# Interleaving the first row maxima with the modulation rows, and starting the second group's maxima ahead of the first scores

### What is the reference?

```python
mod = (_silu(L0_c) @ L0_wmod).reshape(L0_c.shape[0], 6, 1, -1)      # the same for L1_c, L1_wmod
sa, ca, ga, sb, cb, gb = (mod[:, 0], mod[:, 1], mod[:, 2], mod[:, 3], mod[:, 4], mod[:, 5])
ga = (2 * (ga >= 0) - 1) * jnp.maximum(jnp.abs(ga), 0.25)
h = _layernorm(x, axis=-1) * (1 + ca) + sa
...
scores = jnp.einsum('bhqd,bhkd->bhqk', q, k)        # 16 heads of 16
scores = jnp.where(causal[None, None], scores, NEG)
scores = (scores + bias[None]) / jnp.sqrt(jnp.float32(D))
w = jax.nn.softmax(scores, axis=-1)
ctx = jnp.einsum('bhqk,bhkd->bqhd', w, v).reshape(b, s, e)
```

### What was edited?

The first layer's modulation rows go to banks 2 and 3 and the second's to banks 4 to 6. On TensorE the first group's units use two banks, 0 and 1: eight units stand behind the first layer's rows, four behind each bank of the second layer's rows, twelve after that. The rows are turned after the maxima. VectorE takes its gate operations between the maxima, after units 6 and 20. For the first sequence, eleven of the second group's units stand ahead of the first head's scores, and the other 21 are spread over the next seven heads, three to each. TensorE's loop over sequences is rotated so that the first attention core stands outside of it.

```diff
--- before.py
+++ after.py
@@ -46,6 +46,8 @@
 
 
 V_AFTER = (1, 3, 4, 5)
+FIRST_UNITS = 8
+EARLY_UNITS = 11
 
 
 ROW = E + 2
@@ -265,7 +267,7 @@
 
         def mod_kinds(layer):
 
-            n, at = ((4, 0), (6, 1024))[layer]
+            n, at = ((4, 1024), (6, 2048))[layer]
             return ps_flat[0:B, at:at + n * E].rearrange("p (k e) -> p k e", e=E)
 
         mod_gates = [mod_kinds(0)[:, 0:4:3, :], mod_kinds(1)[:, 2:6:3, :]]
@@ -970,17 +972,19 @@
                 resid_of(0, i)
             for i in range(2):
                 v_out(0, i)
+            head_maxima(0, 0, (0, 1), 0, FIRST_UNITS - 2)
             dve.wait_ge(s["in_wo0"], 32)
             gate_rows(0)
             dve.wait_ge(s["rows_gate"], 1)
             v.scalar_tensor_tensor(out=mod_row[:, ROW_GABO, :], in0=mod_row[:, ROW_GATE0, :], scalar=4.0,
                                    in1=bo_bc[0:B, :], op0=ALU.mult, op1=ALU.mult).then_inc(s["rows_gate"], 1)
+            head_maxima(0, 0, (0, 1), FIRST_UNITS - 2, FIRST_UNITS + 12)
             gate_rows(1)
+            head_maxima(0, 0, (0, 1), FIRST_UNITS + 12, 32)
+            max_resid(0, 0)
             dve.wait_ge(s["modT_ps"], 2)
             mod_out(0, 6)
             mod_out(1, 0)
-            head_maxima(0, 0, (0, 1, 4, 5), 0, 32)
-            max_resid(0, 0)
             with dve.Fori(0, B - 1) as b:
                 a_core(b, True)
                 ln_stats(2 * b + 2, b * NT)
@@ -1337,13 +1341,15 @@
                 last.then_inc(s["modT_ps"], 1)
 
 
-            def mod_rows(layer):
+            def mod_rows(layer, between=None):
 
                 first = (2 * E, 0)[layer]
-                for bank in ((0, 1), (2, 3, 4))[layer]:
+                for i, bank in enumerate(((2, 3), (4, 5, 6))[layer]):
                     for c in range(KE):
                         last = mm(ps[0:B, bank, :], scT[:, layer, c, :], wmod[layer][:, c, first:first + 512],
                                   start=(c == 0), stop=(c == KE - 1))
+                        if between is not None and c == KE - 1:
+                            between(i)
                     first += 512
                 last.then_inc(s["rows_ps"], 1)
 
@@ -1433,12 +1439,19 @@
                         if between is not None:
                             between(i)
 
-                km_scores(0)
-                pe.wait_ge(s["a_vc"], 2 * b + 2)
-                pe.wait_ge(s["b_x"], NT * b + 1)
-                max_units(b, 1, (6, 7), 0, 4)
-                for h in range(1, HG):
-                    km_scores(h, lambda i, h=h: max_units(b, 1, (6, 7), 4 * h + i, 4 * h + i + 1))
+                if isinstance(b, int) and b == 0:
+                    max_units(b, 1, (6, 7), 0, EARLY_UNITS)
+                    km_scores(0)
+                    for h in range(1, HG):
+                        u = EARLY_UNITS + 3 * (h - 1)
+                        km_scores(h, lambda i, u=u: max_units(b, 1, (6, 7), u + min(i, 3), u + min(i + 1, 3)))
+                else:
+                    km_scores(0)
+                    pe.wait_ge(s["a_vc"], 2 * b + 2)
+                    pe.wait_ge(s["b_x"], NT * b + 1)
+                    max_units(b, 1, (6, 7), 0, 4)
+                    for h in range(1, HG):
+                        km_scores(h, lambda i, h=h: max_units(b, 1, (6, 7), 4 * h + i, 4 * h + i + 1))
                 turn_max(b, 1)
                 pv(0)
                 pv(1)
@@ -1504,27 +1517,27 @@
             project_v(0)
 
             pe.wait_ge(s["in_mod1"], 16)
-            pe.wait_ge(s["a_h"], KE)
+            pe.wait_ge(s["a_r1"], 2)
             mod_rows(0)
-            pe.wait_ge(s["a_r1"], 3)
-            pe.wait_ge(s["in_mod2"], 16)
-            mod_rows(1)
-            pe.wait_ge(s["rows_plain"], 4)
-            pe.wait_ge(s["a_vc"], 2)
-            turn_mod_rows()
             pe.wait_ge(s["in_const"], 16 * 6)
             pe.wait_ge(s["preset"], 3)
-            pe.wait_ge(s["rows_gate"], 3)
+            max_units(0, 0, (0, 1), 0, FIRST_UNITS)
             pe.wait_ge(s["a_r1"], 4)
-            max_units(0, 0, (0, 1, 4, 5), 0, 32)
+            pe.wait_ge(s["a_vc"], 2)
+            pe.wait_ge(s["in_mod2"], 16)
+            mod_rows(1, lambda i: max_units(0, 0, (0, 1), FIRST_UNITS + 4 * i, FIRST_UNITS + 4 * i + 4))
+            max_units(0, 0, (0, 1), FIRST_UNITS + 12, 32)
             turn_max(0, 0)
-            pe.wait_ge(s["a_r1"], 4)
+            pe.wait_ge(s["rows_plain"], 4)
+            turn_mod_rows()
             pe.wait_ge(s["modT_done"], 6)
             pe.wait_ge(s["in_wo0"], 32)
             pe.wait_ge(s["pre_pool"], 4)
-            with pe.Fori(0, B - 1) as b:
-                a_core(b, True)
+            a_core(0, True)
+            with pe.Fori(0, B - 2) as b:
                 b_all(b, True)
+                a_core(b + 1, True)
+            b_all(B - 2, True)
             a_core(B - 1, False)
             b_all(B - 1, False)
```

### What does the profiler show before the change?

How to read it: one execution, slowest core, us unless ns; L and a number is a source line. 1 busy time by engine, 2 the same in 40 slices (tenths; PEclk the granted TensorE clock), 3 DMA queues, 4 the chain that set the end, 5 groups by cost and what they waited for, 6 DMA issues and landing times.

```text
span 1087.0 us, 16459 instructions
## 1 busy us (share of the span) xinstructions
PE 981.9 (90%) x5744; PEld 676.1 (62%) x5745; DVE 547.9 (50%) x1422; ACT 374.1 (34%) x673; POOL 226.5 (21%) x200
## 2 busy tenths in 40 slices
PE   6779998899899975989899989989999999999996
PEld 4245575557455743767777777777777655566663
DVE  2663657364736463344755673674556454233332
ACT  2245313531353143334543552464354221111110
POOL 3042100210011000003402400430340005245552
PEclk9889899999999999889999999999999999999998
DMA  7980900090018001220000000000021572422220
GB/s 215 206 233 17 102 2 0 15 102 1 1 27 89 1 2 54 102 88 1 1 2 1 20 0 0 0 19 0 0 97 40 213 270 79 107 66 78 77 66 11
DMA packets 49332, 65.33 MB, mean 60 GB/s; under 512 B 11117, under 2 KB 41716, under 8 KB 48774
## 3 DMA queue, kind: packets, MB, share of 16 engines
q1 hardware_dynamic: 45212, 56.38, 22.4%
q0 software_dynamic: 4080, 8.42, 2.6%
HBM read 42.88 MB, written 11.87 MB: 50 GB/s over the span
## 4 chain that ended last, share of the span: by engine, by line
PE 73%; DVE 12%; issue 6%; ACT 5%; DMA 1%; POOL 1%; DVEq 0%; SPq 0%; POOLq 0%; ACTq 0%
PE ps L1311 14%; PE ps L1596 9%; PE ps L1324 8%; PE ps L1770 7%; PE ps L1686 5%; PE ps L1385 3%; PE ps L1787 3%; PE ps L1404 3%; DVE arena L930 3%; PE ps L1584 2%; PE ps L1651 2%; PE ps L1428 2%; PE ps L1284 2%; PE ps L1363 2%; ACT arena L717 2%
## 5 line engine op out<-in xcount | busy, mean ns | idle before, releaser
L930 DVE TENSOR_REDUCE arena<-ps 128x1 f32<-128x512 f32 (+3 forms) x256 | 119.8, 488 | 52.6 <-PE ps L1387 46.5
L1596 PE MATMUL ps<-arena_parts,gates_bc_parts 128*128 128x512 f32 x384 | 109.6, 408 | 4.2 <-DVE arena L1055 3.7
L633 ACT ACTIVATE arena<-ps 128x1280 f32<-128x1280 f32 x64 | 77.5, 1236 | 96.9 <-PE ps L1430 96.4
L526 POOL TENSOR_TENSOR rnorm<-ssq,minus_half 128x8 f32<-128x8 f32 x32 | 52.7, 1646 | 245.3 <-DVE ssq L1048 245.3
L1385 PE MATMUL ps<-arena 99*128 99x512 bf16 (+3 forms) x256 | 81.1, 326 | 13.9 <-DVE arena L930 9.5
L1311 PE MATMUL ps<-arena_parts,gates_bc_parts 128*128 128x512 f32 x256 | 86.6, 429 | 2.3 <-ACT arena_parts L590 1.9
L839 DVE SCALAR_TENSOR_TENSOR utmp<-ps,gates_bc 128x256 f32<-128x256 f32 x64 | 27.0, 422 | 118.5 <-PE ps L1686 57.2
L1596 PEld LDWEIGHTS ps<-arena_parts,gates_bc_parts 128*128 128x128 f32 x384 | 69.9, 190 | 24.8 <-DVE arena L1055 9.3
L1770 PE MATMUL ps<-arena,gates_bc 128*128 x184 | 82.9, 593 | 0.5 <-ACT gates_bc L788 0.5
L1428 PE MATMUL ps<-arena 102*128 102x512 bf16 (+3 forms) x256 | 66.3, 306 | 7.4 <-DMA arena<-arena 4.6
L1045 DVE TENSOR_REDUCE ssq<-arena 128x8 f32<-128x1024 f32 x32 | 39.0, 1219 | 56.0 <-ACT arena L717 55.5
(11 more groups left out here) (209 smaller groups left out, 1942.4 us busy)
## 6 DMA issues: line engine op xcount, KB each, us to landing
arena<-arena SPq DMA_DIRECT2D x96, 128.0 KB, 6.2
arena<-in_gu SPq DMA_DIRECT2D x8, 1024.0 KB, 13.8
WA<-in_dn SPq DMA_DIRECT2D x8, 512.0 KB, 12.2
routed_rows<-arena SPq DMA_DIRECT2D x23, 129.0 KB, 5.8
gates_bc<-routed_rows SPq DMA_DIRECT2D x23, 129.0 KB, 2.0
x_all<-in_x SPq DMA_DIRECT2D x4, 512.0 KB, 8.2
arena<-in_wkv SPq DMA_DIRECT2D x1, 2048.0 KB
gates_bc<-mod_rows_kept SPq DMA_DIRECT2D x1, 2048.0 KB
```

The source lines that it names most:

```text
L526: gp.tensor_tensor(rnorm[:, u % 2, :], ssq[:, u % 2, :], minus_half[:, :], ALU.pow)\
L633: ac.activation(probs[:, h % 8, :], banks(3 * (h % 2), 3)[:, 0:KM], ACT.Exp, scale=float(D0) ** -0.5).then_inc(s["a_exp"], 1)
L930: v.reduce_max(rowmax[:, h:h + 1, qt], ps[:, banks_of[u % len(banks_of)], 0:(qt + 1) * P], AX_X)\
L1596: last = mm(ps[:, bank + half, :], h[:, c, t * P:(t + 1) * P], w[:, c, col + half * 512:col + half * 512 + 512], start=(i == 0), stop=(i = ...
```

### How fast was the old version?

| | us |
|---|---|
| median of 3 runs | 1086.74 |
| profiled execution | 1088.9 |
| its span | 1087.0 |
| TensorE busy in matmuls | 981.9 (90%) |
| VectorE busy | 547.9 (50%) |
| ScalarE busy | 374.1 (34%) |
| GpSimd busy | 226.5 (21%) |

### What was predicted before the run?

It took a transfer to bound the opening until about 36 us; first group 4 us later, early units near 5 us saved, but the queue of zero stores leaves 0.5 to 1 us slower: 1087.5 us, range 1083.5 to 1091.5.

### What happened to the run time?

Change in run time: +0.68%.

The changed kernel is slower. Its median is 1094.13 us (1093.14 to 1094.42) against 1086.28 us, of four runs each; the ratio is 1.0068, 95% interval 1.005 to 1.0085, or 7.4 us (0.0068 x 1086.28).

What follows compares the result with a forecast made beforehand.

Steps and rivals of the forecast that it cites:

- The transfer's bound: Opening: the stacked rows' transfer, not an engine, binds until about 36 us; first maxima can start some 4 us sooner.
- The end of the first group: First group's maxima on TensorE and VectorE: 36.0 + 16 + 5.2 = 57.2 us, against 53.3 before, 4 us later.
- one way to be slower outright: Opening: TensorE's wait from 31.5 to 36 us drops its clock, first group ends near 60 us, time 1090.5 us.
- The gain of the early units: Second group's maxima: eleven units fill the travel, seven heads carry three units instead of four; near 5 us saved.
- The queue: Second group's maxima travel behind 23 zero stores ending at 81.7 us, landing at 84.8; ninth head's scores began at 84.30 before.

### Why was the prediction wrong?

It forecast hardly any change, 0.5 to 1 us slower, 1087.5 us in 1083.5 to 1091.5; measured was 1094.13, 0.68% slower.

**The main cause.** The first group of maxima ends 9.1 us later, counted from the first modulation row (34.5 us against 25.4). The group is 32 units; in a unit TensorE forms one tile of masked scores in a bank and VectorE takes its row maximum. Two parts of the change make the 9.1 us, and each had a run of its own. Running the 32 units of the kernel before in two banks instead of four, with nothing else changed, made the group 5.7 us longer (0.57 us a unit against 0.40) and the kernel 0.35% slower (0.22 to 0.47%, or 2.4 to 5.1 us). In the changed kernel, putting the second layer's modulation rows back ahead of the units made the group 3.5 us shorter (31.0 us against 34.5). 5.7 + 3.5 = 9.2, the whole of it, by one trace of each kernel. The gate operations that now stand among the maxima and the earlier start cancel: with the rows put back the group took 31.0 us, the same as with two banks alone. Starting eleven units of the second group early wins 1.7 us back, which leaves the 7.4 us that were measured.

**The transfer's bound: right.** The prediction read from the DMA rate that the units can't start before about 36.0 us, when the stacked rows of queries and keys have arrived; the first started at 36.08, and TensorE stood idle for 5.56 us in front of it, with the second layer's rows standing behind.

**The end of the first group: wrong, and the step that failed.** The forecast was 36.0 + 32 x 0.5 + 5.2 = 57.2 us; the group's maxima were turned at 61.4. Three terms were too small. From the first unit to the turn 25.3 us passed, against 21.2 in the forecast. The units took 17.5 us of them (what the other two terms leave) instead of 16: they were priced at full clock, from a stretch of the second group at 1.00, but the clock was 0.55 from 36.1 to 43.5 us and 0.50 from 57 us on, and there four units take 2.28 us instead of 2.07. The second layer's rows took 6.5 us instead of 5.2, counted from each bank's start to the next unit: 2.8 for the first bank, in the slow stretch, and 1.8 for each of the other two. And the second layer's gate operations, 1.3 us in which VectorE takes no maximum, had no term in the sum at all; in the kernel before they stood ahead of the group, from 38.4 to 39.8 us. The sum is 17.5 + 6.5 + 1.3 = 25.3 us.

**Why the clock matters with two banks and not with four.** With two banks TensorE can form a tile only once VectorE has emptied the bank, so a slower matmul comes into the cycle: 0.57 us a unit at clock 0.50 and 0.52 at 0.98. With four banks VectorE never waits: 0.40 us a unit, though the clock was 0.50 from 41.2 to 47.6 us before, too. Two stretches of before, with the busy times of TensorE, its weight loads, VectorE, ScalarE and GpSimd, and the granted clock behind them:

```profile
41.20:47.60 6.40, 6.40 (x33) 3.43 (x34) 6.40 (x17) 2.61 (x3) 0.00 (x0) 0.50 1.15 230
47.60:53.30 5.70, 3.64 (x25) 1.43 (x24) 5.68 (x15) 1.27 (x2) 0.00 (x0) 0.98 1.17 140
```

The prediction named one way to be slower outright: that the wait for the stacked rows drops the clock and the group ends near 60 us. The end is near, and the clock did fall over that wait: it was 0.69 from 30.5 to 36.0 us, and 0.50 in the first eight units. But the wait is not needed for it: with six products put into the wait TensorE was busy at clock 1.00 up to 36.2 us, the clock fell 2.5 us into the units (0.52 from 39.6 to 50.2 us), and the group took 36.8 us instead of 34.5. The Trainium skill, "TensorE: Matmul & The Clock Gate", section "A second HAM failure mode: psum-queue depth-cycling", says of another kernel, which cycles through PSUM banks, that TensorE idles briefly between groups of matmuls, often enough for the clock to swing between its two levels. The trace of two banks alone has such gaps (eight waits for a bank from 38 to 58 us, 1.8 us in total) and the low level, but it held 0.50 for 17 us and did not swing. The four-bank trace swings, and its low level lies where TensorE's modelled busy time had no gaps (6.40 of 6.40 us); there the measurement decides: gaps inside the stretch do not account for it. What takes the clock in the units stays open.

**The gain of the early units: too large.** For the first sequence eleven units of the second group now stand ahead of the first scores. The forecast took near 5 us from that. Its own terms give less: 3.5 us from seven heads with three units instead of four, 2.1 from the four units that had stood behind the first head, and 2 lost by the later start, 3.6 in all. The trace gives 1.7: the first scores start 3.2 us later behind the turn, the stretch to the second turn is 5.6 us shorter, and 0.7 is lost ahead of the ninth head. Put into the kernel before by themselves they won nothing (1087.48 us, ratio 1.0004, 0.9994 to 1.0014), since the second group's stacked rows come too late for them: they waited 3.5 us.

**The queue: right in kind, too short in size.** The prediction said that the second group's maxima travel behind the 23 zero stores, which would end at 81.7 us, and would land 3.1 us later, at 84.8. The stores were issued until 85.4 us, because the first group ended later, the maxima were issued at 85.89, and the ninth head's scores began at 90.66 us, after a wait of only 0.27 us for them: 5.2 us behind the stores and not 3.1. In the changed kernel this bound and the chain of work end almost together. That is why removing one cost alone shows nothing: with the second layer's rows put back ahead of the units the first group gave 3.5 us, the scores then waited 3.15 us for the travel, and ran at clock 0.62 for 4.5 us behind that wait, which cost 1.1 us more (29.0 us to the layer norm instead of 27.9); the time stayed at 1094.33 us. With the zero stores moved behind the travel as well it fell to 1089.89. The Trainium skill, "DMA: Bandwidth & Descriptors", section "Two DMAs through the same engine are not ordered", says that within one queue of one engine descriptors start in order; the traces are in line with that, with 5.9 us from the end of issuing the small rows (84.23 us) to the scores (90.09) behind the stores, and no wait at all with the stores behind them.

**What stays open.** With the rows put back and the stores moved the kernel is still 0.24% slower than before (0.09 to 0.4%), and two banks are left in it. Whether the change's order with four banks would win wasn't tried: the rows hold the banks. The zero stores moved by themselves weren't tried either; in the changed kernel only 0.27 us of waiting for the travel stood there to be won.

### What carries over to other kernels?

Price a hand-over between two engines from a stretch with the same number of buffers and the clock that the new stretch will have: halving the banks put the matmul's time into every cycle, 0.40 to 0.57 us a unit, which more overlap could not pay for. Before work is put behind a wait in an in-order engine, ask what else stands in that queue, here 5.2 us of rows that had run while the transfer was under way. And when one cost is taken away and the time doesn't move, look for the next wait behind it (here a small transfer behind 23 large stores) before calling the cost harmless.

### What did the runs show of the hardware that was not expected?

The low clock came with a wait ahead of it and without one. In the changed kernel it fell during the wait of 5.56 us (0.69 from 30.5 to 36.0 us, 0.50 from there to 40.7). With that wait filled by products it fell 2.5 us into the units (0.52 from 39.6 to 50.2), though TensorE had been busy at 1.00 for 8.7 us ahead of a wait of 0.85 us. In the kernel before it fell about a microsecond into the units (1.00 from 39.9 to 40.7 us, 0.50 from 41.2 to 47.6), with two waits of 1.7 and 0.9 us ahead of them, and was back at 0.98 while units were still running. With the same units in two banks it was 0.50 from the first of them, at 38.8 us, to 58.

Waiting for a small transfer can cost more than the wait. Behind waits of 3.15 and 2.77 us ahead of the ninth head's scores (with the second layer's rows put back ahead of the units, and with the units in three banks) the clock was 0.62 and 0.59 for some 4 us, and the work up to the layer norm took 29.0 us; behind the wait of 0.27 us in the changed kernel, and with no wait in the run with the zero stores moved behind that transfer, the clock was 1.00 and the same work took 27.9.
